# Attention scores from fp16 pairs on 32 rows a head, in place of bf16 stacks of 112 rows

## What was changed

q and k come from the projection on 128 partitions as 4 heads x 32 rows, each channel twice. Both are scaled by a power of two (worked out from the weights early in the kernel, and undone by the scale of the exponential). `k_high` is k in fp16 and `k_low` its rest, both on all 32 rows; `q_pair` holds the fp16 part of q on 16 rows and its rest on the other 16. A score is then two matmuls of 32 rows (against `k_high` and `k_low`) that accumulate, and for the exponentials a third of 2 rows that adds minus the maximum; each head has its own row group. No q, k or maximum goes through DRAM any more, and the maxima of a unit are the two key chunks of one head, the next unit's those of the next head.

```diff
-        qs = [part([128, NH, T], BF16) for _ in range(4)]
-        ks = [part([128, NH, T], BF16) for _ in range(4)]
+        q_pair = [part([128, 2, T], F16) for _ in range(NP)]
+        k_high = [part([128, 2, T], F16) for _ in range(NP)]
+        k_low = [part([128, 2, T], F16) for _ in range(NP)]
+        minus = [part([128, T], BF16) for _ in range(B)]
+        ones_row = part([128, 128], BF16)
...
+        def max_tile(m, e):
+            qt, h = divmod(m % NM, NH)
+            return h, qt, e
...
             def minus_max(half):
...
-                sp.dma_start(neg_dram[:, c * UNITS0:c * UNITS0 + n, :].rearrange("k v t -> v k t"), negm[0:n, :, :]
-                             ).then_inc(s_neg_stored, 16)
-                sp.wait_ge(s_neg_stored, 16 * (half + 1))
...
+                for k in range(2):
+                    rows = minus[img][k:97 + k:32, :]
+                    sp.dma_start(rows[:, Q_AT[c]:Q_AT[c] + TILES0 * 128].rearrange("h (i t) -> h i t", t=128),
+                                 negm[0:UNITS0, k, :]).then_inc(s_minus_max[c], 16)
...
-            for p in range(NP):
-                store_parts(sp, p)
...
-                stack(sp, p, 0, late=False)
...
+            minus_max(0)
...
+            def take_product(n):
+                p, k = divmod(n, PER_PAIR)
+                what, c = FIRST[n]
+                to, of = {"q": (q32, 0), "k": (k32, 1)}[what]
+                act.wait_ge(s_score, n + 1)
...
+                nc.scalar.activation(chunk(to, c), two(2 * place_of(n)), ACT.Identity, bias=qk_bias[:, of:of + 1],
+                                     scale=qk_scale[:, of:of + 1]).then_inc(s_taken, 1)
...
-            def max_chunk(m, c):
...
-                    last = columns(ps[:, bank, 0:CH], 128, q[0:ROWS_L, h, it * 128:(it + 1) * 128],
-                                   k[0:ROWS_L, h, c * CH:(c + 1) * CH])
...
+            def max_matmuls(m, e):
+                img, v = divmod(m, NM)
+                p, im = divmod(img, 2)
+                bank = max_bank(nth_chunk(m, e))
+                for k in (k_high, k_low):
+                    first = k is k_high
+                    if v < NM - 1:
+                        h, qt, c = max_tile(m, e)
+                        g = slice(32 * h, 32 * h + 32)
+                        last = nc.tensor.matmul(ps[:, bank, 0:CH], q_pair[p][g, im, qt * 128:(qt + 1) * 128],
+                                                k[p][g, im, c * CH:(c + 1) * CH], start=first, stop=not first,
+                                                tile_position=(32 * h, 0))
...
-                    for j in range(2):
-                        h = 2 * pair + j
-                        last = columns(ps[:, 2 * place + j, 0:Q_COLS[c]], KT, k[0:ROWS_ALL, h, at:at + KT],
-                                       q[0:ROWS_ALL, h, Q_AT[c]:Q_AT[c] + Q_COLS[c]])
+                    for step in range(3):
+                        for j in range(2):
+                            h = 2 * pair + j
+                            g = slice(32 * h, 32 * h + 32)
+                            to = ps[:, 2 * place + j, 0:Q_COLS[c]]
+                            if step < 2:
+                                last = nc.tensor.matmul(to, (k_high, k_low)[step][p][g, im, at:at + KT], q_pair[p][g, im, n],
+                                                        start=(step == 0), stop=False, tile_position=(32 * h, 0))
+                            else:
+                                last = nc.tensor.matmul(to, ones_row[32 * h:32 * h + 2, :], minus[s][32 * h:32 * h + 2, n],
+                                                        start=False, stop=True, tile_position=(32 * h, 0))
...
-            rests()
-            lows()
+            split_k(0)
+            split_k(1)
+            split_q()
             add2(1)
             group_front("31", mv, gmean)
```

More of the change, by code:

```diff
@@ L58 @@
 SPS_RANGE = 2.0**14
+NORMED = 40.0
+assert NORMED**2 > 2 * T
+QK_RANGE = 2.0**15
+LEAST = 1e-6
+EXPONENT = 0x7F800000
 QN, QP, QW = -128.0, 127.0, 3.0
-F32, BF16, F16, I16 = mybir.dt.float32, mybir.dt.bfloat16, mybir.dt.float16, mybir.dt.int16
+F32, BF16, F16, I16, I32 = (mybir.dt.float32, mybir.dt.bfloat16, mybir.dt.float16, mybir.dt.int16,
+                             mybir.dt.int32)
 ALU = mybir.AluOpType
@@ L123, in build @@
         table_loaded = sb("table_loaded", [128, 1])
-        q_bias = sb("q_bias", [128, 1])
+        size_w = sb("size_w", [128, 2 * 128])
+        size_b = sb("size_b", [128, 2])
+        size_gn = sb("size_gn", [128, 2])
+        reach = sb("reach", [128, 1])
+        bound = sb("bound", [128, 2])
+        bound_top = sb("bound_top", [2, 1])
+        bound_diag = sb("bound_diag", [2, 2])
+        ones2 = sb("ones2", [2, 128])
+        qk_scale = sb("qk_scale", [128, 2])
+        qk_bias = sb("qk_bias", [128, 2])
+        exp_scale = sb("exp_scale", [128, 1])
         half_b_out = sb("half_b_out", [128, 1])
@@ L207, in build @@
         xs = [part([128, T]) for _ in range(NP)]
[L208 to L212, removed]
+        q32 = part([128, 2, T])
+        k32 = part([128, 2, T])
+        q_taken_off = part([128, 2, T], F16)
         mx = [part([128, 2, NM]) for _ in range(2)]
@@ L282, in build @@
         s_pool_sums = sem("s_pool_sums")
[L283 to L286, removed]
+        s_q_masked = sem("s_q_masked")
+        s_k_high = sem("s_k_high")
+        s_q_split = sem("s_q_split")
+        s_k_split = sem("s_k_split")
+        s_sizes = sem("s_sizes")
+        s_bound_sum = sem("s_bound_sum")
+        s_bound = sem("s_bound")
+        s_bound_turned = sem("s_bound_turned")
+        s_bound_top = sem("s_bound_top")
+        s_bound_diag = sem("s_bound_diag")
+        s_bound_spread = sem("s_bound_spread")
+        s_scales = sem("s_scales")
         s_minus_max = [sem(f"s_minus_max{c}") for c in range(2)]
-        s_stored = [[sem(f"s_stored_{of}{part}") for part in range(3)] for of in "qk"]
-        s_neg_stored = sem("s_neg_stored")
         s_score = sem("s_score")
@@ L429, in nth_stats @@
             return list(STATS).index(name) + 1
[L433 to L463, removed]
         @block.sync
@@ L599, in _ @@
                 link(nc.gpsimd.memset(v_rest[32 * h:32 * h + KREST, :, DK:2 * DK], 1.0))
-            for img in range(B):
-                last = nc.gpsimd.memset(ks[img][96:128, :, :], 1.0)
-            link(last)
+            link(nc.gpsimd.memset(ones_row[:, :], 1.0))
             for img in range(B):
@@ L614, in _, with chunk, low_k, split_q @@
                 pool.wait_ge(s_pool_sums, p + 1)
[L617 to L627, removed]
-            rests()
-            lows()
+            def chunk(a, c):
+                return a[:, :, c * CH:(c + 1) * CH]
+            def low_k(p, c):
+                pool.wait_ge(s_k_high, 2 * p + c + 1)
+                nc.gpsimd.tensor_tensor(chunk(k_low[p], c), chunk(k32, c), chunk(k_high[p], c), ALU.subtract
+                                        ).then_inc(s_k_split, 1)
+            def split_q(p, c):
+                pool.wait_ge(s_q_masked, 2 * p + c + 1)
+                if (p, c) == (0, 1):
+                    pool.wait_ge(s_q_split, 1)
+                nc.gpsimd.tensor_tensor(chunk(q_pair[p], c), chunk(q32, c), chunk(q_taken_off, c), ALU.subtract
+                                        ).then_inc(s_q_split, 1)
+            split_q(0, 1)
+            for c in range(2):
+                low_k(1, c)
+            for c in range(2):
+                split_q(1, c)
             pool.wait_ge(s_x_l2, 2 * NP)
@@ L678, in pad, with sizes, bounds, bound_diagonal @@
                 last.then_inc(s_padded, 1)
+            def sizes():
+                act.wait_ge(s_par, 16)
+                nc.scalar.activation(size_gn[:, :], par[:, AT["gn_w"][0]:AT["gn_b"][1]], ACT.Abs).then_inc(s_sizes, 1)
+                nc.scalar.activation(size_w[:, :], par[:, AT["wq"][0]:AT["wk"][1]], ACT.Abs).then_inc(s_sizes, 1)
+                nc.scalar.activation(size_b[:, :], par[:, AT["bq"][0]:AT["bk"][1]], ACT.Abs).then_inc(s_sizes, 1)
+                act.wait_ge(s_sizes, 3)
+                nc.scalar.activation(reach[:, :], size_gn[:, 0:1], ACT.Identity, bias=size_gn[:, 1:2], scale=NORMED
+                                     ).then_inc(s_sizes, 1)
+            def bounds():
+                act.wait_ge(s_bound_sum, 1)
+                for of in range(2):
+                    nc.scalar.activation(bound[:, of:of + 1], ps[:, 5, of:of + 1], ACT.Identity,
+                                         bias=size_b[:, of:of + 1]).then_inc(s_bound, 1)
+            def bound_diagonal():
+                act.wait_ge(s_bound_top, 1)
+                nc.scalar.activation(bound_diag[:, :], P("ident")[0:2, 0:2], ACT.Copy, scale=bound_top[:, 0:1]
+                                     ).then_inc(s_bound_diag, 1)
             def exponentials():
@@ L755, in rows2, with chunk, high_k, mask_q @@
                         ACT.Copy).then_inc(s_copied2[1], 1)
[L758 to L768, removed]
```

(196 more changed lines are left out.)

104 lines of the change are left out of this document (57 added, 47 removed).

## The program it belongs to

```python
x = x + _L0_conv_ref(_gn(x), ...)      # 3x3 convolution, kernels mixed for each image
x = x + _L1_conv_ref(_gn(x), ...)      # quantised 3x3 convolution in 4 groups
x = x + _L2_conv_ref(_gn(x))           # 2D cosine transform
x = x + _L3_conv_ref(_gn(x), ...)      # attention

def _L3_conv_ref(x, w_proj, b_proj, gn_w, gn_b, w_out, b_out):
    xs = group_norm(x) * gn_w + gn_b                      # (B, 784, 64)
    qkv = (xs @ w_proj.T + b_proj).reshape(B, H * W, N_HEADS, 3 * D_K)
    q, k, v = jnp.split(qkv, 3, axis=-1)
    attn = jnp.einsum('bihk,bjhk->bijh', q, k) * D_K ** 0.5
    attn = jax.nn.softmax(attn, axis=2)
    h = jnp.einsum('bjhk,bijh->bihk', v, attn).reshape(B, H * W, N_HEADS * D_K) @ w_out.T + b_out
    return h * jax.nn.sigmoid(h) + xs
```

## Where the time went without the edit

| | |
|---|---|
| median of 3 runs | 282.14 us (277.8 to 283.56) |
| the profiled execution's own time | 275.11 us |
| its span on the slowest core | 273.1 us (cores 268.7 to 273.1) |
| TensorE matmul busy | 212.7 us (78%), 1502 matmuls |
| TensorE weight load busy | 98.1 us (36%) |
| VectorE busy | 196.2 us (72%) |
| ScalarE busy | 138.9 us (51%) |
| GpSimd busy | 55.4 us (20%) |
| DMA moved | 15.89 MB, mean 58 GB/s |

### Its profile

How to read it: one execution, slowest core, us unless ns; L and a number is a source line. 1 busy time by engine, 2 the same in 40 slices (tenths; PEclk the granted TensorE clock), 3 DMA queues, 4 the chain that set the end, 5 groups by cost and what they waited for, 6 DMA issues and landing times.

```text
span 273.1 us, 4095 instructions; the slowest of 8 cores (268.7 to 273.1 us)
## 1 busy us (share of the span) xinstructions
PE 212.7 (78%) x1502; PEld 98.1 (36%) x1502; DVE 196.2 (72%) x458; ACT 138.9 (51%) x199; POOL 55.4 (20%) x43
## 2 busy tenths in 40 slices
PE   0297994899960779197699299999999999999762
PEld 0195442444650758034233123333333333232110
DVE  4879996627299757599989158898789979651336
ACT  1258402866410152424556156766667667788562
POOL 8990000000089400115400000000200001420200
PEclk9999999999997595779979779999999999999995
DMA  7900005892000016960489200006200260006401
GB/s 183 276 17 4 0 2 89 134 140 43 2 1 0 2 59 188 202 139 1 179 166 208 45 0 2 2 4 23 13 1 6 13 20 4 0 6 22 71 1 59
DMA packets 7984, 15.89 MB, mean 58 GB/s; under 512 B 2620, under 2 KB 6140, under 8 KB 7836
## 3 DMA queue, kind: packets, MB, share of 16 engines
q1 hardware_dynamic: 7964, 15.62, 31.6%
HBM read 8.92 MB, written 3.26 MB: 45 GB/s over the span
## 4 chain that ended last, share of the span: by engine, by line
PE 43%; DVE 26%; DMA 11%; issue 9%; ACT 4%; SPq 3%; POOL 2%; POOLq 1%; DVEq 0%; ACTq 0%
PE ps L1034 21%; PE ps L1134 10%; DVE arena L1534 3%; DMA neg_dram<-arena 3%; DVE quarter L1289 3%; DVE arena L1538 2%; DMA arena<-k_dram 2%; PE ps L977 2%; DMA x<-x_in 2%; PE ps L962 2%; DMA arena<-arena 2%; PE ps L1129 2%; SPq L488 2%; DVE bn L1271 2%; DVE arena L1395 1%
## 5 line engine op out<-in xcount | busy, mean ns | idle before, releaser
L1538 DVE TENSOR_REDUCE arena<-ps 128x1 f32<-128x392 f32 x164 | 84.7, 560 | 20.5 <-PE ps L1034 19.2
L852 ACT ACTIVATE arena<-ps 128x768 f32<-128x768 f32 (+1 forms) x96 | 75.3, 824 | 35.1 <-PE ps L1034 34.6
L1034 PE MATMUL ps<-arena 112*128 112x392 bf16 (+2 forms) x384 | 83.7, 345 | 10.2 <-DMA arena<-k_dram 5.8
L1034 PEld LDWEIGHTS ps<-arena 112*128 112x128 bf16 (+1 forms) x384 | 32.2, 100 | 74.5 <-DVE arena L1538 29.2
L1134 PE MATMUL ps<-arena 128*32 128x400 f32 (+1 forms) x384 | 42.1, 511 | 0.3 <-ACT arena L852 0.3
L638 POOL TENSOR_TENSOR arena<-arena 128x784 f32<-128x784 f32 x3 | 5.5, 1843 | 105.7 <-DMA arena<-arena 105.7
L962 PE MATMUL ps<-arena 128*128 128x392 f16 x96 | 17.5, 329 | 5.4 <-DMA arena<-arena 5.2
L665 ACT ACTIVATE root<-tot 128x1 f32<-128x1 f32 (+1 forms) x8 | 1.6, 202 | 37.6 <-DVE tot L1287 37.6
L734 ACT ACTIVATE arena<-ps,arena 128x784 int16<-128x784 f32 x16 | 14.6, 914 | 11.5 <-PE ps L962 11.0
L1534 DVE TENSOR_REDUCE arena<-ps 128x2 f32<-128x784 f32 x18 | 16.3, 966 | 2.4 <-PE ps L1034 2.4
L934 PE MATMUL ps<-arena 128*64 128x392 f32 x96 | 16.3, 494 | 0.4 <-issue 0.4
(11 more groups left out here) (155 smaller groups left out, 249.6 us busy)
## 6 DMA issues: line engine op xcount, KB each, us to landing
arena<-arena SPq DMA_DIRECT2D x32, 84.2 KB, 2.6
arena<-k_dram SPq DMA_DIRECT2D x8, 196.0 KB, 7.4
arena<-q_dram SPq DMA_DIRECT2D x8, 196.0 KB, 7.0
q_dram<-arena SPq DMA_DIRECT2D x6, 196.0 KB, 2.4
k_dram<-arena SPq DMA_DIRECT2D x6, 196.0 KB, 2.3
arena<-k_dram SPq DMA_DIRECT2D x4, 294.0 KB, 6.0
arena<-q_dram SPq DMA_DIRECT2D x4, 294.0 KB, 7.8
arena<-w_in SPq DMA_DIRECT2D x1, 1152.0 KB, 11.8
```

What stands on the lines that cost most here:

```text
L852: nc.scalar.activation(probs[f % 2][:, 2 * pair:2 * pair + 2, 0:Q_COLS[c]], two(2 * place, Q_COLS[c]), ACT.Exp).then_inc(s_taken, 1)
L1034: return nc.tensor.matmul(to[0:rows, :], stationary, moving, start=start, stop=stop)
L1538: v.tensor_reduce(mx[img % 2][:, c, unit:unit + 1], ps[:, max_bank(n + c), 0:CH], AX.X, ALU.max).then_inc(s_max_taken, 1)
```

## Forecast, written ahead of the run

TensorE was taken to bound the attention's loop, busy 9.89 of 10 us. 282 + 28 (loop) + 2 (last units) - 3 - 7 (removed waits) = 302 us, taken as 300, between 283 and 320 eight times in ten.

## Timing with the edit

Run time went up by 27.5%.

The kernel took 354.43 us, the median of 5 runs (354.16 to 355.43), against 282.14 us before. It is slower by about 72 us. The ratio is 1.275, with a 95% interval of 1.272 to 1.279, where only the undisturbed runs of each are compared (the kernel before took 277.8 us in those).

A forecast was written before the change was run, and what follows sets the result against it.

The forecast's parts named there:

- the added matmuls: Attention's loop: six score and four maximum matmuls a unit add 28 us over 79 units, 2 us over the last 21.
- waits that go away: Removed DMAs and stores: at most some 3 us back before the maxima, about 7 us at TensorE's idle stretch.
- every step of the loop: One matmul, or several side by side, in the attention's loop: priced at 0.178 us from eight matmuls in 1.42 us.
- seven steps, less one at the seams: A loop unit: three score steps, four maximum steps, about six after overlap; with half a weigh 1.47 us against 1.11.
- 3 us ahead of the maxima: Start of the maxima: removed stack DMAs return at most some 3 us, as VectorE has its own work until 113.96 us.
- 7 at the wait of 150 to 155 us: Stores of minus the maximum leave TensorE idle then and at half clock after; removing them returns about 7 us.
- the tail: Last 21 units, scores alone: three steps and half a weigh, 0.93 us against the exponential's 0.82, 2 us more.
- four row groups that overlap nearly freely: Rival in the loop, also across units: VectorE's 1.12 us a unit sets the pace, 273 us; faster by over 2%: 0.1.
- no overlap at all: Rival in the loop: row groups don't run side by side, ten steps a unit, well over 340 us; no separate chance.

## Afterwards

### Why the prediction missed the time, though not the direction

The prediction said slower, 300 us, between 283 and 320: some 30 us for the added matmuls, which overlap in part, less 10 us for waits that go away. The kernel took 354.43.

**The step that failed is the clock.** The sum priced every step of the loop (one matmul, or several side by side) at 0.178 us, the full clock's, as the kernel before had it. In the new kernel the granted clock was 0.50 (1.2 GHz) on the slowest core from about 133 to 311 us, with TensorE busy 50.00 of every 50 us in the loop. That core ended at 352.6 us, and a core of the same run that was back at the full clock at 141 us ended at 279.8. The 73 us between them are clock alone, since the program is the same; the slowest core's span grew by 79.5 us in all (from 273.1). The main cause is the number of rows that the matmuls use: with the old kernel's maximum and score matmuls cut from 112 and 114 rows to 32, and nothing else on TensorE changed, it took 363.97 us in place of 283.39, all eight cores at half clock through most of the loop. The other way round, with only the maxima of the new kernel put on 128 rows, all cores had the full clock through the loop and it took 317.87 us; and with 24 full-row matmuls put into the loop once, all eight cores were at the full clock from 160 us on, and it took 296.76 us. The same 24 on 32 rows brought no core of the profiled run back, and three cores that came into them at 1.00 or 0.81 left them at 0.50.

The full clock is lost before the loop, among the 32-row maxima that run ahead and their waits for VectorE: on the slowest core it was 1.00 from 130 to 132 us and 0.50 from 134 on. Rows count there too, as with the maxima on 128 rows the clock stayed at 1.00 through such a wait (TensorE busy 0.80 of 2 us). Before the change the clock was lost as well, after TensorE had stood idle from 150 to 155 us, but the loop of 112-row matmuls restored it within some 5 us. The Trainium skill, "TensorE: Matmul & The Clock Gate", Part 1, says that the throttled clock is the default and that activity of the array releases it. The traces agree that it takes work to get the clock back, but a TensorE that was busy without a gap stayed at 0.50 for over 170 us here, and what decided in these runs was the rows that its matmuls use.

**The price of the matmuls was too high, at the full clock.** The prediction gave a unit seven steps, less one at the seams, 1.47 us against 1.11. From one transposition of maxima to the same one an image later, on core 0 of the new kernel:

```profile
176.52 0.28 PE L1141 MATMUL ps<-par,arena 128*13 128x128 f32 x1
...
210.81 0.28 PE L1141 MATMUL ps<-par,arena 128*13 128x128 f32 x1
```

That is 34.29 us for 25 units, 1.37 each; on core 4, at half clock, they stand at 204.06 and 263.79 us: 59.73, 2.39 each. In the kernel before they stand at 179.30 and 209.57 us: 30.27, 1.21 each. The change costs 0.16 us a unit at the full clock, not 0.36, and so about 79 x 0.16 = 13 us, not 28. Both sides of the difference were off by 0.10 us: the new unit was put too high, the old one too low. The timeline of core 0 shows how: between two weighs, from 197.00 to 198.59 us, lie the 20 matmuls of two units, 1.59 us or about nine steps where the prediction had twelve:

```profile
197.00 0.34 PE L1099 MATMUL ps<-arena 32*128 32x392 f16 x1
197.00 0.34 PE L1203 MATMUL ps<-arena 32*128 32x400 f16 x2
```

Three matmuls start at the same 197.00: a maximum and the scores' two heads, which together take the 0.34 us of one. The Trainium skill says the same in Part 3 of "TensorE: Matmul & The Clock Gate", where matmuls on different row groups run concurrently.

**What the removed stores and reads gave back** was forecast at 3 us ahead of the maxima and 7 at the wait of 150 to 155 us. The first maximum came 9.1 us earlier (107.21 us on core 0 against 116.32), as VectorE came earlier to the end of the second pair's cosine transform (99.08 against 105.76), probably for the shorter way from the projection to the first scores; no run tested that. "At most 3" took VectorE's earlier work as fixed, and it wasn't. The gain was lost again in the maxima that run ahead: with TensorE at a mean clock of 0.61 from 107 to 142 us (0.88 before the change, from 116 to 142), the second transposition of maxima came at 142.23 us, against 141.81 before. The wait was gone, and at the third transposition core 0 was 4.3 us ahead (160.50 against 164.80). From there on the loop's 0.16 us a unit took it back; the tail, forecast at 2 us, cost 1.3 (from the last transposition to the end 32.4 us against 31.2).

**The two other ways in which it might end** were four row groups that overlap nearly freely (273 us), and no overlap at all (over 340 us). The overlap was well on the first way, and still the time was that of the second. A time near a rival's doesn't show the rival's mechanism. The full-clock cores show what the forecast would have met without the clock: 279 and 280 us in this run, 6 to 7 us over the old kernel's slowest core, and just below its range. So the direction was right mostly by luck: of the 79.5 us, less than 7 come from what the prediction weighed, and the rest from a clock that it took as given.

What stays open: why one core gets the clock back at 140 us, others at 173 and one at 311. They run the same instructions, some microseconds apart, and which core is last changes from run to run. Nor was any number of rows between 32 and 112 tried.

### What to carry to other kernels

Before splitting a matmul of many rows into tiles of 32, look at the granted clock of the stretch and at what stands just before it: a loop that is fed at half clock has to be able to earn the full one, and 32-row matmuls here didn't. Put some dense work on all rows at the loop's entry (one burst of 24 matmuls of 128 columns cost up to 8 us here and saved 58), and compare the spans and clocks of all cores, since a mean or a single core can hide the one that sets the time.

### What the runs showed of the hardware beyond that

- The loop has two lasting states with TensorE busy nearly all the time: a clock of 1.00 that held for some 128 us on one core (142 to 270), and 0.50 that held for 178 us on another (133 to 311).
- A dense burst of 32-row matmuls took a core from the full clock (0.93 in the burst's 6 us) to 0.50 in the 9 us behind it, while the mixed loop of 32-row matmuls and weighs held it on others.
- Where full-row and 32-row matmuls alternate, each change between them cost some 0.08 us, and the maxima no longer ran beside the scores: with the maxima on 128 rows a unit took 1.91 us, against 1.37.
- A busy share of 50.00 of 50 us hides a factor of 1.7 in work done (335 against 572 matmuls recorded). `weigh`, which hadn't been touched, is where the page shows it: 511 ns of mean length before, 757 after.
